# First cross attention: one engine scales all scores by the inverse temperatures, and TensorE starts without fillers

### Which function is being tuned?

```python
qk = jnp.einsum('bhqd,bhkd->bhqk', Q, K)
scores = qk / math.sqrt(dk)
mean_sim = scores.mean(axis=(-2, -1))
max_sim = scores.max(axis=-1).mean(axis=-1)
probs = jax.nn.softmax(scores, axis=-1)
entropy_proxy = jnp.var(probs, axis=-1, ddof=1).mean(axis=-1)
feats = jnp.stack([mean_sim, max_sim, entropy_proxy], axis=-1)
hidden = jax.nn.gelu(_linear(feats, w1, b1), approximate=False)
hidden = jax.nn.gelu(_linear(hidden, w2, b2), approximate=False)
log_t = jnp.clip(_linear(hidden, w3, b3), LOG_T_MIN, LOG_T_MAX)
t = jnp.exp(log_t)[..., None]
attn = jax.nn.softmax(qk / (2.0 * t), axis=-1)
out = jnp.einsum('bhqk,bhkd->bhqd', attn, V)
```

### What was edited?

Two edits. The seven fillers ahead of the first projection are left out. And `scale` of sequence 2 moves from GpSimd to VectorE, which now scales all four sequences in order; one semaphore takes the place of two. GpSimd's folds follow its bias addition directly.

```diff
         pe.wait_ge(c.cleared, ZEROS)
-        keep_warm(c, pe, outT_bank, 7)
         for ch in range(3):
             project(0, ch)
...
-        scaled = [sem(pre + "scaled_on_vector"), sem(pre + "scaled_on_gpsimd")]
+        scaled = sem(pre + "scaled")
...
-    ON_GPSIMD = 2
 
     def scale(engine, j):
 
-        if j in (0, ON_GPSIMD):
+        if j == 0:
             engine.wait_ge(inv_t_ready, 1)
         for half in range(2):
             heads = half_of(half)
             engine.tensor_tensor(probs[:, j, heads, 0:SC], raw[:, j, heads, :],
                                  inv_t[:, j, heads].unsqueeze(2).broadcast_to([P, XH // 2, SC]), ALU.mult)\
-                .then_inc(scaled[j == ON_GPSIMD], 1)
+                .then_inc(scaled, 1)
...
         pool.drain()
-        if tempered:
-            scale(pool, ON_GPSIMD)
         for i in range(B + 2):
             if i < B - 1:
                 fold(i)
...
         def exp(j, half):
             heads = half_of(half)
             if tempered:
-                before = 0 if j == ON_GPSIMD else 2 * (j - (j > ON_GPSIMD))
-                act.wait_ge(scaled[j == ON_GPSIMD], before + half + 1)
+                act.wait_ge(scaled, 2 * j + half + 1)
...
             for j in range(B):
-                if j != ON_GPSIMD:
-                    scale(dve, j)
+                scale(dve, j)
```

### What did one profiled run look like?

One profiled execution on the slowest core, in us unless ns is written; L12 is line 12 of the kernel. 1 busy time (PEld: TensorE's weight loads), 2 busy tenths in 40 slices (PEclk: granted clock), 3 DMA queues, 4 the chain that ended last, 5 costly groups with the idle time before them and its releaser, 6 DMA issues. The chain is left out here.

```text
span 279.3 us, 4786 instructions; the slowest of 8 cores (276.3 to 279.3 us)
## 1 busy us (share of the span) xinstructions
PE 250.6 (90%) x1697; PEld 169.5 (61%) x1697; DVE 207.7 (74%) x389; ACT 153.8 (55%) x297; POOL 121.1 (43%) x122
## 2 busy tenths in 40 slices
PE   6999999987894988999978999799999979899992
PEld 3787979565531355854766767678874657444452
DVE  0486868599599779747866999889978976556664
ACT  1464656643658058724659987987203574454430
POOL 9022332322169066152403698968834221231342
PEclk9999999999999799999999999799999999999999
DMA  6998100000000000000003719000000000000001
GB/s 162 313 334 270 29 1 2 0 2 0 2 1 0 0 0 4 0 2 2 2 0 58 259 40 239 35 0 4 1 0 2 0 2 0 2 1 0 0 0 40
DMA packets 5895, 12.64 MB, mean 45 GB/s; under 512 B 1744, under 2 KB 3440, under 8 KB 5744
## 3 DMA queue, kind: packets, MB, share of 16 engines
q1 hardware_dynamic: 5728, 12.08, 14.7%
q10 hardware_dynamic: 144, 0.26, 0.3%
HBM read 11.73 MB, written 0.29 MB: 43 GB/s over the span
## 5 line engine op out<-in xcount | busy, mean ns | idle before, releaser
L1573 POOL TENSOR_TENSOR m_state<-m_state,m_c_wide 128x512 f32<-128x512 f32 x31 | 38.5, 1273 | 10.6 <-DMA m_c_wide<-m_c_scratch 5.6
L66 PE MATMUL psum<-zeros 128*128 128x512 bf16 x128 | 36.5, 409 | 3.9 <-DVE x_sum L772 1.4
L1908 DVE TENSOR_TENSOR_SCAN m_state<-m_decay,psum 128x1024 f32<-128x1024 f32 (+1 forms) x17 | 36.3, 2154 | 3.1 <-PE psum L1683 2.0
L259 POOL TENSOR_TENSOR probs<-probs,row_inv 128x512 f32<-128x512 f32 x16 | 16.5, 1046 | 44.9 <-DVE row_inv L497 44.9
L1719 PE MATMUL psum<-m_state,w_constants 128*128 128x256 f32 x128 | 32.1, 396 | 0.1
L1719 PEld LDWEIGHTS psum<-m_state,w_constants 128*128 128x128 f32 x128 | 24.3, 199 | 4.8 <-POOL m_state L1573 1.3
L1810 ACT ACTIVATE m_decay<-m_delta,m_minus_a 128x254 f32<-128x254 f32 (+1 forms) x56 | 24.8, 524 | 2.9 <-DVE m_state L1908 2.9
L101 POOL TENSOR_TENSOR rstd<-var_eps,minus_half 128x1 f32<-128x1 f32 (+1 forms) x18 | 11.0, 612 | 35.1 <-DVE var_eps L94 35.1
L66 PEld LDWEIGHTS psum<-zeros 128*128 128x128 bf16 x128 | 12.0, 105 | 17.9 <-issue 6.7
L419 ACT ACTIVATE probs<-probs 128x512 f32<-128x512 f32 x16 | 10.1, 629 | 17.3 <-DVE probs L488 17.2
L1058 ACT ACTIVATE x_probsT<-psum 77x512 f32<-77x512 f32 x32 | 17.1, 590 | 4.0 <-PE psum L950 4.0
(11 more groups left out here) (280 smaller groups left out, 584.3 us busy)
## 6 DMA issues: line engine op xcount, KB each, us to landing
m_c_wide<-m_c_scratch SPq DMA_DIRECT2D x8, 512.0 KB, 7.2
w_gated<-in_gated SPq DMA_DIRECT2D x1, 1936.0 KB, 20.4
w_mamba<-in_mamba SPq DMA_DIRECT2D x1, 1013.0 KB, 15.9
w_cross<-in_cross SPq DMA_DIRECT2D x1, 519.5 KB, 8.1
w_experts<-in_experts SPq DMA_DIRECT2D x1, 516.0 KB, 11.8
w_queries<-in_queries SPq DMA_DIRECT2D x2, 256.0 KB, 4.8
w_values<-in_values SPq DMA_DIRECT2D x1, 512.0 KB, 6.8
w_a_out<-in_a_out SPq DMA_DIRECT2D x1, 512.0 KB, 9.5
```

The costliest lines, as they stand in the source:

```text
L66: pe.matmul(bank[:, :], c.zeros16[:, 0:P], c.zeros16[:, :], start=True, stop=True)
L259: pool.tensor_tensor(probs[:, q % 4, :, :], probs[:, q % 4, :, :], row_inv[:, q % 4, :].unsqueeze(2).broadcast_to([P, 4, P]), ALU.mult).th ...
L1573: engine.tensor_tensor(part, part, rows, ALU.mult).then_inc(done, 1)
L1908: dve.tensor_tensor_scan(state[:, k % R, some], decay[:, k % R, some], drive_banks(k)[:, some], 0.0, ALU.mult, ALU.add).then_inc(scanned, 1)
```

### How fast was the old version?

| what | value |
| --- | --- |
| time, median of 3 (lowest to highest) | 299.04 us (280.08 to 299.98) |
| the profiled execution | 281.05 us, span 279.3 us |
| spans of the cores | 276.3 to 279.3 us |
| PE busy | 250.6 us (90% of the span) |
| DVE busy | 207.7 us (74%) |
| ACT busy | 153.8 us (55%) |
| POOL busy | 121.1 us (43%) |
| inverse temperatures ready, first scale starts | 100.2 us |
| fillers (`keep_warm`) in all | 128 matmuls |

### What was expected?

VectorE, not GpSimd, was taken to end the scaling, with PE waiting for the first inverse. 280.08 + 0.3 (scaling) + 0.2 (head) gave about 280.6 us; range 278.5 to 284 us for the change, to 300.5 us with timing spread.

### Did it help?

Run time went up by 1.4%.

The changed kernel is slower by 1.4%: the ratio to the kernel before is 1.0143, 95% interval 1.0099 to 1.0186. Over 25 executions the kernel before stood at 281.3 us (median), so 1.4% is about 4.0 us. The medians of the first comparison, 285.57 us against 299.11 us, show the opposite only because most executions of the kernel before were disturbed there; the ratio leaves disturbed executions out.

What follows compares the result with a forecast made beforehand.

Steps and rivals of the forecast that it cites:

- this stage: Scaling of the sequences up to the first inverse, ended by VectorE: +0.3 us, between -1.5 and +1.
- The step: Scaling to first inverse: VectorE's eight halves end at about 8.3 us, 0.6 us later than now; +0.3 us claimed.
- strongest way to a slower end: Slow pace at the head lasting through two more rounds of projections and scores, inverse late too: 6 us together, 286 us.
- the two terms: Scaling up to the first inverse, +0.3 us (-1.5 to +1), and head without its fillers, +0.2 us (0 to +2).
- Within 2%: Whole kernel: the changed time lies within 2% of the kernel before, chance 0.87.

### Why the prediction missed

The main cause, outright: with the scaling on VectorE alone, the first inverse reaches TensorE 1.7 us later after the first scale (10.9 us, 9.2 us before). TensorE stands idle for 3.23 us ahead of it (0.50 us before), and its granted clock falls to the half level on all eight cores (0.50 to 0.54 in the lowest stretch of 2 us). With only this part of the change made, the kernel's ratio was 1.0114, about 3.2 us of the measured 4.0 us. The stretch from the first scale to VectorE's copy of the router's logits grew from 25.9 us to 29.3 us, and the 3.4 us split into three:

- 0.6 us, the longer scaling itself: with GpSimd's third fold held back until the first inverse was made, the stretch took 26.5 us on the two cores where the clock stayed at 1.00.
- 1.1 us, the copy of the first inverse, which takes 1.31 us in place of 0.33 us: with ten fillers in TensorE's wait, the clock stayed at 1.00 on all cores, the copy was still slow, and the stretch took 27.6 us.
- 1.8 us, the clock: 29.3 us less 27.6 us (29.32 less 27.56).

The other cause is the head: with only the seven fillers taken out the ratio was 1.0042, about 1.2 us (0.2 to 2.2). This is the less certain one: the average core's span grew by only some 0.35 us with it.

Point by point:

- That VectorE's scaling would end 8.3 us after its start, as two folds move under it and cost some 2 us. Right: it took 8.41 us, where eight undisturbed halves would take 6.3 us.
- That TensorE's order holds the next copies behind the inverse, so that ScalarE's earlier copies are worth nothing. Right: the copies began 3.4 us sooner after the first scale, and TensorE then waited.
- That this stage would cost 0.3 us, between -1.5 and +1. Here it failed; the stage cost 3.4 us. The end of the scaling, put 0.6 us later (0.7 us measured), was taken at half without a reason, and the row sum, the reciprocal and the copy between it and the inverse were taken at their old length. But the same early exponentials that feed the first two folds feed the third, too. It waited for them before; now it waits only for VectorE's first row sum, and so starts beside the copy of the first inverse.
- The trap stood in the trace of the kernel before: there the same fold already ran beside the copy of the second inverse, which took 1.52 us (110.51 us). It cost little: TensorE turned that inverse only at 113.48 us, and stood idle for 0.52 us in between. The change moved the collision to the first inverse, the one that TensorE has to wait for.
- The step also had no term for TensorE's pace. The prediction took up the slow pace at the head and in its strongest way to a slower end, but not at the wait for the first inverse, which it named itself. This wait was to grow on both sides, and it did: by 1.05 us, as TensorE finished its turns sooner after the first scale, and by 1.7 us, as the inverse came later. The twelve fillers ahead of it ended 7.0 us after the first scale in the old order, where ScalarE's copies were awaited, and 6.8 us in the new one, long before the inverse.
- That without the fillers at the head the slow pace may last somewhat longer: +0.2 us, between 0 and +2. The direction held and the size was too small: 1.2 us measured (0.2 to 2.2). It was read from one core, where the first eight matmuls took 2.04 us even behind the fillers. On core 6 of the same trace they took 1.13 us, so the fillers do work on some cores.
- The forecast was 280.6 us, 0.5 us above the fastest execution of the kernel before, 280.08 us. Two things separate it from the measured 285.3 us (281.3 plus 4.0): the kernel before stands at 281.3 us over 25 executions, so the start of the sum was 1.2 us low, and the change costs 4.0 us and not 0.5 us. The upper bounds of the two terms add up to 3 us, 283.1 us and not the 284 us given; the measured 4.0 us (2.8 to 5.2) lies above those 3 us. "Within 2%" had the chance of 0.87 and came true, but with a slowdown of 1.4% that is clear of noise, where next to none was forecast.

That the clock would hold behind a wait of about 2 us was expected before the third fold was moved, and was a miss as well: it held on two cores of eight.

### What carries over to other kernels?

When work is moved so that one engine's results come sooner and another's later, list every instruction that the sooner ones set free, to the last of them, and look at what stands beside each on an engine that it can slow down. Where TensorE then waits for the later ones, compare its new idle time with that of the kernel before (here 3.23 us and 0.50 us) and give the clock a term of its own: here 1.8 us of 3.4 us. Fillers belong to an order of work; when the order changes, they must be placed and counted again, and their worth read on all cores, since the slowest one decides.

### What did the hardware show that was not expected?

- VectorE's copy of 128x128 (the spread inverse) ended with GpSimd's fold whenever the two overlapped. It took 0.23 us alone and 1.31 us when the fold had started 0.27 us ahead of it (110.89 and 111.16 us), and it ended 0.08 us behind the fold's end: 112.47 and 112.39 us. The same 0.08 to 0.09 us stand between the ends of fold and copy in the kernel before, for the second inverse (111.95 and 112.03 us) and even for the first, whose 0.33 us thus held a short wait (109.25 and 109.34 us). The reciprocal beside the same fold took its usual 0.25 us. The Trainium skill (SBUF — State Buffer, Who interferes with whom) says that a VectorE copy can need the port pair that it shares with GpSimd, and that whoever issues first holds it for the whole instruction. The copy that ends with the fold agrees.
- The same idle time of TensorE, 2.13 to 2.15 us on all eight cores of one execution, let the clock fall on six of them and not on two, and the stretch behind it took from 26.5 to 28.9 us. Behind 1.1 us at the same place it fell on none of eight cores, behind 3.2 us on all 16 of two kernels.
- At the head the matmuls of the fillers take 0.45 us each (3.17 us for 7), twice the 0.23 us of the ten later ones (2.32 us), while the granted clock of these stretches reads 1.00. There the granted clock does not show the pace, and it has to be read from the durations.
- Where the clock fell it came back at different times: on the changed kernel the stretch took 28.4 us on the best core and 29.7 us on the worst, with the same wait ahead of it.
- The clock also falls at other places, on some cores and not on others: in the trace of the kernel before, the stretches of 4 us near 68, 90, 148, 176 or 272 us read 0.57 to 0.73 on seven of the eight cores, and none does in this stage.
